# Expert loop of a two-layer attention and expert kernel: the gate's scaling on VectorE, the weights' rests on GpSimd

### What is the reference?

```python
x = hidden_states.reshape(-1, h)                 # 2048 tokens x 128
tidx, tw = _gate(x, gate_w, gate_bias)           # 8 of 64 experts for each token
w_dense = zeros((T, E)).at[arange(T)[:, None], tidx].add(tw)
def body(acc, ws):
    wg, wu, wdn, cw = ws
    hmid = silu(x @ wg) * (x @ wu)
    return (acc + cw[:, None] * (hmid @ wdn), None)
y, _ = scan(body, zeros_like(x), (We_gate, We_up, We_down, w_dense.T))
shared = silu(hidden_states @ Ws_gate) * (hidden_states @ Ws_up) @ Ws_down
return y + shared
```

### Which lines change?

GpSimd no longer scales the gate. VectorE does, at the end of each round, for the round after it; the wait for the routing weights and for the gate's activation moves with it. The wait of the old scaling for the buffer of `scaled` falls away, since VectorE runs in order. The weights' rests of the units from 2 on move from VectorE to GpSimd, which waits for the rounded weights alone.

```diff
         @block.gpsimd
         def _(pool):
-            for n in range(NG, N):
-                pair, g = n // NG - 1, n % NG
-                if g == 0:
-                    pool.wait_ge(comb_loaded[pair % 2], 32 * (pair // 2 + 1))
-                pool.wait_ge(silu_ready, n + 1)
-                if n >= NG + 2:
-
-                    pool.wait_ge(hid_ready, n - 1)
-                nc.gpsimd.tensor_tensor(scaled[:, n % 2, :], gate[:, n % 2, :], comb[:, pair % 2, 512 * g:512 * g + 512], ALU.mult).then_inc(scaled_ready, 1)
+            for unit in range(2, UNITS):
+                pool.wait_ge(w_hi_ready, unit + 1)
+                nc.gpsimd.tensor_tensor(w_lo[:, unit % SLOTS, :], raw[:, unit % RAWS, :], w_hi[:, unit % SLOTS, :].bitcast(F32), ALU.subtract).then_inc(w_ready, 1)
...
+            def scale(n):
+                pair, g = n // NG - 1, n % NG
+                if g == 0:
+                    dve.wait_ge(comb_loaded[pair % 2], 32 * (pair // 2 + 1))
+                dve.wait_ge(silu_ready, n + 1)
+                nc.vector.tensor_tensor(scaled[:, n % 2, :], gate[:, n % 2, :], comb[:, pair % 2, 512 * g:512 * g + 512], ALU.mult).then_inc(scaled_ready, 1)
+
...
                     hidden(n)
                 if n:
                     low(n - 1)
-                if n % NG == 0 and 2 <= n // NG + 1 < UNITS:
-                    weights_rest(n // NG + 1)
+                if NG <= n + 1 < N:
+                    scale(n + 1)
```

### Where does the old version spend its time?

The page is one execution under the profiler, slowest core; times in us unless marked ns, Lnnn a source line. Parts: engine busy times, 40 slices in busy tenths (PEclk is TensorE's granted clock), DMA queues, the critical chain, the costliest instruction groups (busy, mean ns, idle before and its releaser), DMA issues. The chain is left out here.

```text
span 868.3 us, 13258 instructions
## 1 busy us (share of the span) xinstructions
PE 794.9 (92%) x4368; PEld 636.6 (73%) x4368; DVE 694.3 (80%) x1723; ACT 479.7 (55%) x1091; POOL 273.6 (32%) x250
## 2 busy tenths in 40 slices
PE   6989998979999999996789997469999999999997
PEld 4658886758889888886647886447777777777775
DVE  2588876478978798895458885748999999999998
ACT  5798844644434443440178883435666666666664
POOL 0054430211010100100014442006565566666653
PEclk9999997989999999999889999679999999999999
DMA  9000000073565645456000000046575666666571
GB/s 300 5 1 1 1 1 25 7 212 110 170 160 164 164 158 159 121 165 164 0 1 1 2 2 26 11 96 134 136 156 139 152 140 148 145 144 151 138 156 57
DMA packets 64724, 87.34 MB, mean 101 GB/s; under 512 B 38544, under 2 KB 48528, under 8 KB 58128
## 3 DMA queue, kind: packets, MB, share of 16 engines
q1 hardware_dynamic: 64368, 85.82, 38.5%
q10 hardware_dynamic: 288, 0.68, 0.2%
HBM read 66.04 MB, written 20.45 MB: 100 GB/s over the span
## 5 line engine op out<-in xcount | busy, mean ns | idle before, releaser
L1135 POOL TENSOR_TENSOR f1e_scaled<-f1e_gate,f1e_comb 128x512 f32<-128x512 f32 x128 | 167.8, 1311 | 161.6 <-ACT f1e_gate L1216 103.7
L1268 DVE TENSOR_TENSOR f1e_hid_lo<-f1e_hid,f1e_hid_hi 128x512 fp32r<-128x512 f32 x132 | 188.9, 1431 | 0.1
L1223 ACT ACTIVATE f1e_hid_hi<-f1e_hid 128x512 fp32r<-128x512 f32 x132 | 83.5, 632 | 72.6 <-DVE f1e_hid L1264 62.6
L1216 ACT ACTIVATE f1e_gate<-f1e_g 128x512 f32<-128x512 f32 x132 | 79.0, 598 | 39.6 <-PE f1e_g L1144 33.9
L1264 DVE TENSOR_TENSOR f1e_hid<-f1e_scaled,f1e_u 128x512 f32<-128x512 f32 x128 | 86.4, 675 | 12.0 <-POOL f1e_scaled L1135 12.0
L944 DVE TENSOR_TENSOR f0t_mixed<-f0t_act_w,f0t_weight 128x512 f32<-128x512 f32 x64 | 42.5, 683 | 39.9 <-PE f0t_weight L737 39.9
L737 PE MATMUL f0t_weight<-f0t_row_in,f0t_key_in 128*128 128x128 f32 x512 | 66.3, 279 | 7.0 <-DMA f0t_row_in<-slot_rows 6.9
L799 ACT ACTIVATE f0t_act_w<-f0t_feed 128x512 f32<-128x512 f32 x64 | 38.0, 597 | 61.8 <-PE f0t_feed L718 61.8
L737 PEld LDWEIGHTS f0t_weight<-f0t_row_in,f0t_key_in 128*128 128x128 f32 x512 | 64.1, 195 | 10.2 <-DMA f0t_row_in<-slot_rows 8.3
L831 POOL TENSOR_TENSOR f0t_rows<-f0t_ex,f0t_inverse 128x64 f32<-128x64 f32 x16 | 6.5, 406 | 196.0 <-DVE f0t_bar L897 196.0
L718 PE MATMUL f0t_feed<-main_xnT,early_downT 128*128 128x256 f32 x256 | 62.7, 393 | 5.0 <-ACT f0t_act_w L799 5.0
(11 more groups left out here) (217 smaller groups left out, 1755.2 us busy)
## 6 DMA issues: line engine op xcount, KB each, us to landing
f1e_comb<-comb_rows SPq DMA_DIRECT2D x64, 512.0 KB, 6.3
slot_keys<-f0t_key_out SPq DMA_DIRECT2D x16, 1024.0 KB, 3.9
f1e_raw<-in_pairs SPq DMA_DIRECT2D x32, 192.0 KB, 6.4
slot_rows<-f0t_row_out SPq DMA_DIRECT2D x16, 128.0 KB, 3.7
f0t_row_in<-slot_rows SPq DMA_DIRECT2D x128, 16.0 KB, 3.4
main_x<-in_x SPq DMA_DIRECT2D x1, 1024.0 KB, 10.0
early_downT<-in_downT SPq DMA_DIRECT2D x1, 1024.0 KB, 8.6
early_up<-in_up SPq DMA_DIRECT2D x1, 1024.0 KB, 10.4
```

What stands on the lines that cost most here:

```text
L1135: nc.gpsimd.tensor_tensor(scaled[:, n % 2, :], gate[:, n % 2, :], comb[:, pair % 2, 512 * g:512 * g + 512], ALU.mult).then_inc(scaled_read ...
L1216: nc.scalar.activation(gate[:, n % 2, :], g_bank[n % 2][:, :], ACT.Silu).then_inc(silu_ready, 1)
L1223: nc.scalar.activation(hid_hi[:, n % RING, :], hid[:, n % RING, :], ACT.Copy).then_inc(hi_ready, 1)
L1268: nc.vector.tensor_tensor(hid_lo[:, n % RING, :], hid[:, n % RING, :], hid_hi[:, n % RING, :].bitcast(F32), ALU.subtract).then_inc(lo_read ...
```

### How fast was the old version?

| | |
|---|---|
| time, median of 3 | 867.11 us (864.11 to 869.44) |
| the profiled execution: its time, its span | 870.6 us, 868.3 us |
| expert loop, 590 to 830 us of the span (240 us): PE busy | 240.00 us |
| the same: DVE busy | 233.67 us |
| the same: ACT busy | 148.81 us |
| the same: POOL busy | 145.78 us |
| the same: granted TensorE clock | 0.99 to 1.00 |

### Faster or slower?

Change in run time: -1.5%.

The kernel takes 852.65 us (850.79 to 853.87), against 866.44 us before on the same chip: a ratio of 0.9845, with a 95% interval from 0.9813 to 0.9877, so 13.8 us less. The profiled execution took 853.87 us, with a span of 851.9 us.

A forecast was written before the change was run, and what follows sets the result against it. VectorE narrowly set the expert loop's pace; relieved, it would leave TensorE's 2.07 us a round as the limit. 127 rounds by 0.08 us, about 10 us off, gave 857 us, range 852 to 864.

The forecast's parts named there:

- the overlap: Expert loop: VectorE's rest hardly advances while GpSimd scales, 1,520 ns in the median against 676 at best.
- The pace of TensorE: Expert loop: nine matmuls take 2.07 us a round against 2.14 before; 127 rounds by 0.08 us, about 10 us.
- The slack of VectorE: Expert loop: VectorE stands at 1.8 to 2.05 us a round, just inside TensorE's 2.07.
- The weight rests: Expert loop: a quarter of a 546 ns weight rest leaves VectorE's round; GpSimd does one a unit instead.
- The length of GpSimd's operation: Weight rest of 384 columns on GpSimd, once a unit: an estimated 1.0 us, three quarters of 1.30.
- the bound on its cost: GpSimd's weight rest holds up VectorE once in four rounds, at most 0.25 us a round.
- The way to slower: Expert loop: GpSimd collisions and VectorE's in-order waits idle TensorE; 2.25 us a round, 881 us; slower by over 1% 0.10.

### Why was the prediction right, and where its terms were off?

**The main cause.** The kernel was faster by 13.8 us (852.65 against 866.44 us) because the change ended an overlap: in nearly every round GpSimd's scaling of 1.3 us held up VectorE's rest of the hidden tile, which took 1,520 ns in the median instead of 684. With the scaling alone moved to VectorE the kernel took 852.46 us, the whole gain: VectorE's rests fell by 98.5 us in all (from 188.9 to 90.4), and doing the scalings itself cost it 87.7 us, so that it had 10.8 us less to do; its waits in the loop, for GpSimd's scaling before and for the gate then, fell from 6.3 to 1.4 us. With a GpSimd product of the same size added to every round of the changed kernel, whose result nobody reads or waits for, it took 913.78 us, 61 us more, as much as VectorE's rests and scalings grew. So the overlap costs VectorE such time without any hand-over of data, and it is the larger part of the gain; to the hand-over to GpSimd and back belong at most the 4.9 us of waits.

**How the overlap was recognised.** The prediction read it from one round of the timeline: the rest began under GpSimd's scaling and ended 0.54 us after it. That reading held. With the added product the rests ended 0.56 us after GpSimd's operation, while the product of the round, with one operand in PSUM, kept its 0.69 us under the same overlap. The Trainium skill, on the page "SBUF — State Buffer", section "SBUF: two separate sides", calls the pair of SBUF ports that VectorE and GpSimd share an exclusive lock, held for a whole instruction, which a VectorE instruction with two SBUF inputs needs when GpSimd reads SBUF. These traces agree: the rest, which came second, ended 0.54 to 0.56 us after GpSimd's operation, so that it did nearly all of its 0.68 us after the first had ended.

**The pace of TensorE.** The prediction held that the loop would come to run at TensorE's pace, and took 2.07 us a round from one pair of matmuls in the trace before; it counted on 127 x 0.08 = 10 us, though its own figures, 2.14 and 2.07 us, differ by 0.07. The mechanism was right, the size small: the loop went from 2.149 to 2.039 us a round, 127 x 0.110 = 14.0 us. The term that was off is TensorE's round, which takes 2.03 to 2.05 us in the trace after. In the pair that was read the matmuls started 0.22 to 0.24 us apart with no wait marked, in a round after 0.22 to 0.23 us; what stretched them is not shown. The gain turns on such hundredths, and the measured 852.65 us lies only 0.65 us inside the lower end of the range, 852 to 864.

**The slack of VectorE.** The prediction gave VectorE 1.8 us a round with the overlap of successive instructions, and up to 2.05 with collisions. It overlooked that the product needs the scaling just ahead of it: from start to start these two take 0.72 us, where independent instructions take 0.60. A round is 1.93 us, and a unit of four rounds with one collision 3 x 1.93 + 2.30 = 8.09 us where it was read, 8.15 us with the mean collision; TensorE's is 8.15 us. So the pace is not TensorE's alone. Without one matmul in nine the kernel took 851.72 us, with the rests cut to half their columns 851.81 us, with both cuts 832.75 us in one run: the two engines are limits together.

**The weight rests.** The prediction counted their leaving VectorE as a part of the relief. It is worth nothing here: with them left on VectorE and only the scaling moved the time was the same (852.46 us), and with them alone moved to GpSimd it was 872.61 us, a ratio of 1.0049 (1.0025 to 1.0073) to before. On VectorE a weight rest costs 0.35 us a unit, since part of it fills the wait between scaling and product; on GpSimd it costs VectorE 0.43 us of hold-up in the mean. The length of GpSimd's operation was foreseen well, 1.0 us estimated and 1.02 in the median, and the bound on its cost held: at most 0.25 us a round, and 0.11 measured.

**The way to slower.** The prediction's rival had VectorE's in-order waits for the gate and the routing weights stall TensorE. It did not happen: VectorE's scaling waited 3.4 us for the routing weights ahead of the first scaled round, and from 585 us on 0.5 us in all for the gate and never for the routing weights.

### What carries over to other kernels?

When one VectorE form takes twice its own minimum, lay it beside GpSimd's timeline: if it always ends a fixed time after a GpSimd operation, GpSimd's help may cost most of its length, and the engine that is already full may do the work faster alone, as here. Cost a move in both places (here a weight rest was 0.35 us on VectorE and 0.43 us of hold-up from GpSimd), and test the halves of a change apart. After a gain, look how near the next limit stands: here two engines are within 0.1 us of each other in a unit of 8.15 us, and only relieving both bought more.

### What did the runs show of the hardware?

- The hold-up goes both ways. GpSimd's product of 128x512 took 1.30 us in most rounds of before, and 1.56 us in the median (1.77 at most) as the added operation beside a fuller VectorE; its weight rest of 384 columns took 1.02 us in the changed kernel and 1.46 us in the median where it was added to the old scaling. One of the latter began at 707.70 us under a rest of VectorE that ended at 708.29, and ended 0.88 us after that.
- VectorE's instructions of 512 columns, 0.68 us long, start 0.60 us apart when independent and 0.72 us apart when the second needs the first. An independent one of 384 columns (0.55 us) between the two makes it 1.07 us, so it uses part of that gap.
